# Expert combine of a soft mixture of experts: exponentials with slots on partitions, token maxima in row 0 of the tokens, sums in a 129th column

### What does this kernel compute?

```python
def _L0_ffn_ref(x, norm_g, norm_b, slot_g, slot_b, scale, slot_embeds, Wg, bg, Wu, bu, Wd, bd):
    ...
    x = _layernorm(x, norm_g, norm_b)
    se = _layernorm(slot_embeds, slot_g, slot_b) * scale
    logits = jnp.einsum('bnd,esd->bnes', x, se)
    dispatch = jax.nn.softmax(logits, axis=1)
    combine = jax.nn.softmax(logits.reshape(x.shape[0], x.shape[1], -1), axis=-1)
    slots = jnp.einsum('bnd,bnes->besd', x, dispatch)
    ...
    return jnp.einsum('bns,bso->bno', combine, eout)
...
x = x + _L0_ffn_ref(_layernorm(x, axis=-1), ...)     # the second and the fourth layer
```

### Which lines change?

The combine is written anew. A step is now 128 slots by 512 tokens with the slots on partitions: 8 steps make a chunk of 512 tokens, and 8 chunks the stage (64 steps). The logits come out with the slots on partitions, so the transposes fall away. The maxima of the tokens need logits with the tokens on partitions: one more matmul of 512 columns from the high halves for each step (8 for a chunk), reduced by VectorE. The negated maxima are turned into a row by four small matmuls and written by ScalarE into row 0 of the transposed tokens, so that the logits' matmul subtracts them. ScalarE makes each exponential twice, to fp16 and to fp32, and the slots' constant that row 0 carried comes in as the bias. The experts' output gets a column of ones behind its high half, and the 129th column of each product is the softmax's sum. The product of a step is twelve matmuls of 128 or 129 columns. The output is scaled and added by VectorE alone, and stored two tiles at a time. The removed lines of the combine stand in the listing above; of the diff, the lines that it brings are shown.

```diff
-            nc.scalar.copy(self.eo[:, :, j, 0, :], self.OB[pj][:, :, :]).then_inc(self.out_hi, 1)
+            nc.scalar.copy(self.eo[:, :, j, DM:2 * DM], self.OB[pj][:, :, :]).then_inc(self.out_hi, 1)
         if self.exists(j, 1):
             gelu(j + 1, 1 - pj, 0)
...
-            nc.vector.tensor_tensor(self.eo[:, :, j, 1, :], self.OB[pj][:, :, :], self.eo[:, :, j, 0, :], ALU.subtract)\
+            nc.vector.tensor_tensor(self.eo[:, :, j, 0:DM], self.OB[pj][:, :, :], self.eo[:, :, j, DM:2 * DM], ALU.subtract)\
                 .then_inc(self.out_lo, 1)
...
             chain(pool, tokens.zero, nc.gpsimd.memset(tokens.xn[:, :, :, 0:1], UNIT), 1)
...
+        SUBS = 4
+        NC = BATCH * SEQ // (SUBS * P)
+        STEPS = NC * SB
+        UNITS = 2 * SUBS
+        LEAD, RING, BANKS, OBANKS = 2, 4, 3, 3
+        eh, el = sb("eh", [P, RING, 512], F16), sb("el", [P, RING, 512], F16)
+        e32 = sb("e32", [P, 2, 512])
+        mx, nmx = sb("mx", [P, SUBS, 2]), sb("nmx", [P, SUBS], F16)
+        id16 = sb("id16", [P, P], F16)
+        rs = sb("rs", [P, 2, 2, 1])
+        LB = [pb(f"L{i}") for i in range(BANKS)]
+        MB = [pb(f"M{i}") for i in range(2)]
+        OB = [pb(f"O{i}") for i in range(OBANKS)]
...
+        def on_pool(n):
+            return n % 3 == 2
+        def count(which, n):
+            return sum(1 for m in range(n + 1) if on_pool(m) == which)
+        def wait_low(eng, n):
+            if on_pool(n):
+                eng.wait_ge(low_pool, count(True, n))
+            else:
+                eng.wait_ge(low_dve, count(False, n))
+        def wait_bank_read(eng, n):
+            if on_pool(n):
+                eng.wait_ge(exp_done, n + 1)
+            else:
+                eng.wait_ge(low_dve, count(False, n))
+        def tokens(ch):
+            return slice(ch * SUBS * P, (ch + 1) * SUBS * P)
+        def max_units(n):
+            return [(ch, u) for ch in range(1, NC) for u in range(UNITS)
+                    if n == max(SB * ch - 12 + u, u // 2 - LEAD)]
+        def turn_step(ch):
+            return SB * ch - 4
+        def pair_bank(ch, pair):
+            return OB[(2 * ch + pair) % OBANKS]
         @block.tensor
         def _(pe):
+            def max_logit(ch, u):
+                i, s, h = UNITS * ch + u, u // 2, u % 2
+                wait(pe, maxed, i - 1)
+                if u == 1:
+                    wait(pe, row_ready, ch)
+                tok = slice((ch * SUBS + s) * P, (ch * SUBS + s + 1) * P)
+                nc.tensor.matmul(MB[i % 2][:, :], xT[:, 0, tok], c.seh[:, h * 512:(h + 1) * 512],
+                                 start=True, stop=True).then_inc(max_logits, 1)
+            def keep_busy(times):
+                for _ in range(times):
+                    nc.tensor.matmul(OB[2][:, 0:2 * P], c.seh[:, 0:P], c.seh[:, 0:2 * P], start=True, stop=True)
+            def turn(ch):
+                pe.wait_ge(peak_ready, ch + 1)
+                for s in range(SUBS):
+                    last = nc.tensor.matmul(MB[1][0:1, s * P:(s + 1) * P], nmx[:, s:s + 1], id16[:, :],
+                                            start=True, stop=True)
+                last.then_inc(turned, 1)
+            def logit(n):
+                ch, k = n // SB, n % SB
+                bank = LB[n % BANKS]
+                if n >= BANKS:
+                    wait_bank_read(pe, n - BANKS)
+                if n == 0:
+                    pe.wait_ge(unit_row, 1)
+                if k == 0:
+                    pe.wait_ge(row_ready, ch + 1)
+                sl, tok = slice(k * P, (k + 1) * P), tokens(ch)
+                nc.tensor.matmul(bank[:, :], seC[:, sl], xT[:, 0, tok], start=True, stop=False)
+                nc.tensor.matmul(bank[:, :], c.selD[:, sl], xT[:, 0, tok], start=False, stop=False)
+                nc.tensor.matmul(bank[:, :], seC[:, sl], xT[:, 1, tok], start=False, stop=True).then_inc(logits, 1)
+            def collect(n):
+                ch, k = n // SB, n % SB
+                b, r = ch * BATCH // NC, n % RING
+                pe.wait_ge(exp_hi, n + 1)
+                for pair in range(2):
+                    bank = pair_bank(ch, pair)
+                    if k == 0:
+                        wait(pe, x_ready, 2 * ch + pair - OBANKS + 1)
+                    for q in range(2):
+                        tok = slice((2 * pair + q) * P, (2 * pair + q + 1) * P)
+                        out = bank[:, 2 * q * P:(2 * q + 1) * P + 1]
+                        nc.tensor.matmul(out, eh[:, r, tok], eo[:, b, k, DM:2 * DM + 1],
+                                         start=(k == 0 and q == 0), stop=False, skip_group_check=True)
+                        nc.tensor.matmul(out[:, 0:P], eh[:, r, tok], eo[:, b, k, 0:DM],
+                                         start=False, stop=False, skip_group_check=True)
+                    if pair == 0:
+                        wait_low(pe, n)
+                    for q in range(2):
+                        tok = slice((2 * pair + q) * P, (2 * pair + q + 1) * P)
+                        last = nc.tensor.matmul(bank[:, 2 * q * P:(2 * q + 1) * P + 1], el[:, r, tok],
+                                                eo[:, b, k, DM:2 * DM + 1], start=False,
+                                                stop=(k == SB - 1 and q == 1), skip_group_check=True)
+                    if pair == 0 and k == SB - 1:
+                        last.then_inc(pair_done, 1)
                 last.then_inc(summed, 1)
+            for u in range(UNITS):
+                max_logit(0, u)
+                keep_busy(2)
+            pe.wait_ge(id16_ready, 1)
+            turn(0)
+            keep_busy(4)
+            for n in range(-LEAD, STEPS):
+                if n >= 0 and n + LEAD < STEPS:
+                    logit(n + LEAD)
+                for ch, u in max_units(n):
+                    max_logit(ch, u)
+                if n < 0:
+                    logit(n + LEAD)
+                    continue
+                collect(n)
+                ch = n // SB + 1
+                if ch < NC and n == turn_step(ch):
+                    turn(ch)
         @block.vector
         def _(dve):
+            def peak(ch, u):
+                i, s, h = UNITS * ch + u, u // 2, u % 2
+                if u == 0:
+                    wait(dve, peak_ready, ch)
+                dve.wait_ge(max_logits, i + 1)
+                nc.vector.tensor_reduce(mx[:, s, h:h + 1], MB[i % 2][:, :], AX.X, ALU.max).then_inc(maxed, 1)
+                if u == UNITS - 1:
+                    dve.wait_ge(maxed, i + 1)
+                    wait(dve, turned, ch)
+                    nc.vector.tensor_reduce(nmx[:, :], mx[:, :, :], AX.X, ALU.max, negate=True).then_inc(peak_ready, 1)
+            def low(n):
+                dve.wait_ge(exp_done, n + 1)
+                wait(dve, summed, n - RING + 1)
+                nc.vector.tensor_tensor(el[:, n % RING, :], LB[n % BANKS][:, :], eh[:, n % RING, :], ALU.subtract)\
+                    .then_inc(low_dve, 1)
+            def finish(ch, pair):
+                if pair == 0:
+                    dve.wait_ge(pair_done, ch + 1)
+                else:
+                    dve.wait_ge(summed, SB * (ch + 1))
+                out = pair_bank(ch, pair).ap().rearrange("p (q w) -> p q w", q=2)
+                nc.vector.reciprocal(rs[:, pair, :, :], out[:, :, P:P + 1]).then_inc(inverse_ready, 1)
+                dve.wait_ge(inverse_ready, 2 * ch + pair + 1)
+                for q in range(2):
+                    t = SUBS * ch + 2 * pair + q
+                    last = nc.vector.scalar_tensor_tensor(out=xf[:, t, :], in0=out[:, q, 0:P], scalar=rs[:, pair, q, :],
+                                                          in1=xf[:, t, :], op0=ALU.mult, op1=ALU.add)
+                last.then_inc(x_ready, 1)
+            def stats(ch, pair):
+                dve.wait_ge(x_ready, 2 * ch + pair + 1)
+                for q in range(2):
+                    t = SUBS * ch + 2 * pair + q
+                    nc.vector.bn_stats(c.st[:, t, :], xf[:, t, :])
+            for u in range(UNITS):
+                peak(0, u)
+            for n in range(-LEAD, 0):
+                for ch, u in max_units(n):
+                    peak(ch, u)
+            for n in range(STEPS + 3):
+                if n < STEPS and not on_pool(n):
+                    low(n)
+                ch, k = n // SB - 1, n % SB
+                if ch >= 0 and k < 2:
+                    finish(ch, k)
+                for unit in max_units(n - 1) if n else ():
+                    peak(*unit)
+                if not store and ch >= 0 and 1 <= k < 3:
+                    stats(ch, k - 1)
+        @block.scalar
+        def _(act):
+            def row(ch):
+                act.wait_ge(turned, ch + 1)
+                nc.scalar.activation(xT[0:1, 0, tokens(ch)], MB[1][0:1, :], ACT.Copy, scale=1.0 / UNIT)\
+                    .then_inc(row_ready, 1)
+            def exponentials(n):
+                k = n % SB
```

(105 more changed lines are left out.)

### What did one profiled run look like?

The page is one execution under the profiler, slowest core; times in us unless marked ns, Lnnn a source line. Parts: engine busy times, 40 slices in busy tenths (PEclk is TensorE's granted clock), DMA queues, the critical chain, the costliest instruction groups (busy, mean ns, idle before and its releaser), DMA issues. The chain is left out here.

```text
span 937.9 us, 19033 instructions
## 1 busy us (share of the span) xinstructions
PE 835.2 (89%) x5563; PEld 562.4 (60%) x5563; DVE 675.6 (72%) x1567; ACT 580.9 (62%) x1365; POOL 423.5 (45%) x388
## 2 busy tenths in 40 slices
PE   2659999997689999899998799998689999899998
PEld 1437877776334446667776466664334446667776
DVE  5747777776766653678888499999766663678886
ACT  2847666764267767767666555542367667667665
POOL 2148888886752222401111499997752212301111
PEclk9669999999799999999999799999799999999999
DMA  5010111110000000000000000000000000000000
GB/s 148 1 34 18 52 34 34 35 49 17 1 1 1 1 1 1 2 1 0 0 0 1 0 1 0 0 0 1 0 1 1 1 1 1 2 12 18 20 20 22
DMA packets 18794, 12.48 MB, mean 13 GB/s; under 512 B 3460, under 2 KB 18232, under 8 KB 18744
## 3 DMA queue, kind: packets, MB, share of 16 engines
q1 hardware_dynamic: 16040, 9.23, 3.5%
q0 software_dynamic: 544, 2.10, 0.8%
q10 hardware_dynamic: 2160, 0.53, 0.3%
HBM read 9.76 MB, written 2.10 MB: 13 GB/s over the span
## 5 line engine op out<-in xcount | busy, mean ns | idle before, releaser
L1025 POOL TENSOR_TENSOR x_res<-x_res,moe_comb_part 128x128 f32 (+1 forms) x64 | 29.2, 456 | 211.1 <-DVE x_res L1008 211.1
L895 POOL TENSOR_TENSOR moe_disp_el<-moe_disp_e,moe_disp_eh 128x512 f16<-128x512 f32 x42 | 48.5, 1155 | 152.4 <-ACT moe_disp_e L848 152.4
L777 DVE TENSOR_REDUCE moe_disp_mx<-moe_disp_M 128x1 f32<-128x512 f32 x128 | 83.1, 685 | 37.8 <-PE moe_disp_M L670 37.8
L1045 ACT CAST moe_comb_eh<-moe_comb_T 128x512 f16<-128x512 f32 x128 | 68.7, 589 | 65.1 <-PE moe_comb_T L963 65.1
L986 DVE TENSOR_REDUCE moe_comb_nmx<-moe_comb_L 128x1 f32<-128x1024 f32 x64 | 78.3, 1224 | 32.3 <-PE moe_comb_L L953 32.3
L845 ACT ACTIVATE moe_disp_eh<-moe_disp_L 128x512 f16<-128x512 f32 x128 | 76.4, 597 | 28.9 <-PE moe_disp_L L660 28.2
L972 PE MATMUL moe_comb_O<-moe_eo,moe_comb_eh 128*128 128x256 f16 x512 | 91.2, 273 | 0.0
L974 PE MATMUL moe_comb_O<-moe_eo,moe_comb_el 128*128 128x128 f16 x512 | 87.8, 219 | 0.0
L786 DVE TENSOR_TENSOR moe_disp_el<-moe_disp_L,moe_disp_eh 128x512 f16<-128x512 f32 x86 | 58.5, 684 | 38.6 <-ACT moe_disp_L L851 38.6
L993 DVE TENSOR_TENSOR moe_comb_el<-moe_comb_T,moe_comb_eh 128x512 f16<-128x512 f32 x128 | 82.4, 685 | 2.8 <-ACT moe_comb_eh L1045 2.7
L1765 PE MATMUL att_CUM<-att_kv,upto 128*128 128x360 f32 (+1 forms) x192 | 79.0, 507 | 1.4 <-DVE att_w L1878 0.6
(11 more groups left out here) (324 smaller groups left out, 2372.2 us busy)
## 6 DMA issues: line engine op xcount, KB each, us to landing
x_res<-in_x_dram POOLq DMA_DIRECT2D x2, 1024.0 KB, 11.8
ssm_ew<-in_Wg SPq DMA_DIRECT2D x16, 128.0 KB, 2.0
ssm_ew<-in_Wu SPq DMA_DIRECT2D x16, 128.0 KB, 2.1
ssm_ew<-in_Wd SPq DMA_DIRECT2D x16, 128.0 KB, 2.2
out<-x_res SPq DMA_DIRECT2D x32, 64.0 KB, 1.6
se_nat<-in_slot_embeds ACTq DMA_DIRECT2D x1, 512.0 KB, 5.6
wp_nat<-in_in_proj_w SPq DMA_DIRECT2D x1, 384.0 KB
wout_nat<-in_out_proj_w SPq DMA_DIRECT2D x1, 128.0 KB
```

What stands on the lines that cost most here:

```text
L777: last = nc.vector.tensor_reduce(mx[:, j, c4:c4 + 1], MB[i % 2][:, :], AX.X, ALU.max).then_inc(maxed, 1)
L1045: nc.scalar.copy(eh[:, b, 4 * g:4 * g + 4, :], TB[g][:, :, :]).then_inc(hi_ready, 1)
```

### How fast was the old version?

| | |
|---|---|
| median of 3 runs | 942.2 us (940.88 to 942.61) |
| the profiled execution: its own time, its span | 939.93 us, 937.9 us |
| busy share of the span | TensorE 89%, VectorE 72%, ScalarE 62%, GpSimd 45% |
| first matmul of the combine's logits, first and second mixture layer | 396.9 us, 818.2 us |
| granted clock of TensorE, 840 to 900 us (second combine) | 1.00 |
| in the 20 us from 860: TensorE, VectorE, ScalarE busy | 20.00, 16.53, 13.69 us |

### What was predicted before the run?

TensorE was taken to bound the combine, saving about 13.5 us each; less 7.5 in front and 5 of stalls, plus about 1 from the tail, net 2 to 3 us for each of two combines: 937 us, between 924 and 951.

### What happened to the run time?

Run time went down by 1.2%.

The kernel after takes 929.88 us (928.86 to 931.41) against 941.54 us for the kernel before in the same comparison: a ratio of 0.9881, 95% interval 0.9856 to 0.9906, so 11.7 us faster. The profiled execution has a span of 927.6 us against 937.9.

What follows compares the result with a forecast made beforehand.

Steps and rivals of the forecast that it cites:

- the likeliest case: Whole kernel: 937 us, a net gain of 2 to 3 us for each of two combines; faster 0.57.
- The price of the new step: Combine on TensorE: 512-column matmuls at 0.216 us, twelve of about 128 columns at 0.056; 98 us of matmuls per combine.
- The front: Combine's start: the first chunk's eight maxima stand alone ahead of the first logits, about 7.5 us, priced from the dispatch's reductions.
- the old combine's own stalls: Combine before the change: 32 tiles at 3.49 us, 111.7 us, with no stalls added.
- three causes: New combine's stalls, 0.6 us a chunk, 5 us: VectorE close to TensorE, finishes in a burst, a maximum waiting for row 0.
- VectorE close to TensorE's pace: New combine: VectorE's lows, reductions and finish take about 11 to 12 us a chunk against TensorE's 12.3.
- burst of finishes: New combine: finishes come in a burst, one part of the stalls put at 0.6 us a chunk.
- The strongest way to the other side: New combine: VectorE with waits sets 13.8 us a chunk, each combine about 5 us longer, 952 us; slower 0.30.
- a witness for stalls: Dispatch: its 64 steps lasted 108 us, some 8 more than their matmuls, taken to bear the stalls out.
- The shorter tail: End of the combine: a shorter tail returns about 1 us.

### Why was the prediction right, and which terms were off?

The forecast was 937 us, between 924 and 951, and faster at 0.57. Measured were 929.9 us against 941.5, inside the range and on the side that was forecast, with more than twice the gain of the likeliest case (11.7 us against about 5). The range reached from a gain of 18 us to a loss of 9, so that the time lies in it says little by itself; the terms of the sum say more.

**The cause of the outcome.** The old combine kept TensorE busy without a gap, at 3.49 us for 128 tokens. For 128 tokens the new one drops transposes of 0.87 us and adds two matmuls of 512 columns, 0.43 us. With half of the transposes left out in the loop of the old combine (26 of its 32 tiles), and nothing else changed, the pace fell to 3.05 us and the kernel took 918.9 us against 939.7. With the new matmuls for the maxima issued twice the new kernel took 955.1 us, 25 us more, which is 0.2 us for each of the 128 added matmuls. So the time of both versions' main parts follows TensorE's work. In the second combine the part from the first logits to the last product went from 116.0 to 102.4 us, 13.6 less, and 8.0 us were paid back in front, where the first 512 tokens' maxima must be known before their logits. That leaves 5.7 us there and 4.4 in the first combine.

**The price of the new step was right.** For a step of 128 slots by 512 tokens 1.54 us was forecast and 1.55 came. It rested on distances between starts: 0.216 us for 512 columns, 0.056 for 128 with the weight load hidden. A written duration of a matmul (0.38 and 0.22) would have given more than 4 us. The forecast took the matmuls of a combine from 111.7 to 98 us, and the main part became 13.6 us shorter.

**The front was right in size and half right in kind.** For the first chunk's eight maxima ahead of the first logits 7.5 us was forecast, 8.0 measured. The forecast let VectorE's reductions pace it. In fact TensorE paces its middle: the granted clock is 0.52 of full speed there, the level of 1.2 GHz, and a maximum's matmul with its two fill-in matmuls takes 0.86 us while VectorE waits 0.16. With four units instead of eight the turn came 2.9 us sooner, but the clock was then still at the lower level when the first logits began, and the combine gained 1.4 us in the profile, the kernel 1.9 us by its medians. The front is thus also the time in which the clock comes back: a part of its cost would be paid at the start of the main part anyway, as in the old combine, whose first logits ran at 0.43 us a matmul.

**The term that was off: the old combine's own stalls, put at nothing.** The forecast charged the new combine with 5 us of stalls and the old one with none. In the second combine the new main part lasted 102.4 us, 4.4 above the 98 of its matmuls, so the 5 us were nearly right in size. But the old main part lasted 116.0 us, 4.3 above its 32 tiles at 3.49 us: its first logits, reduction, exponential and transposes stood in a row (about 3.5 us), and the rest was lost at its end. The two nearly cancel, and in the first combine the old main part had 3.4 us of this kind. The forecast left these 4.3 and 3.4 us out of the gain, which is more than it fell short by; a front 0.5 us longer and a tail that did not shorten took some of it back.

**The causes of the new combine's stalls were in part right.** The forecast had 0.6 us of stalls a chunk and named three causes. A wait for the row write was one, and it is real: 0.19 to 0.27 us a chunk. The turn, which the forecast priced with its matmuls alone, takes 0.40 us a chunk, of which these are 0.22; no row shows what holds it for the rest. With both a chunk lasts 13.0 us instead of 12.4, and the rest of the 4.4 us lies at the start and the end of the main part. The other two causes, VectorE close to TensorE's pace and its burst of finishes, cost nothing that can be seen. The forecast had 11 to 12 us of VectorE's work against 12.3 of TensorE's in a chunk; measured were 10.1 us in the second combine and 11.0 in the first, of 13.0. It was priced by written durations, 0.68 us for a reduction or subtraction, and in a stream the next instruction starts after 0.60. The burst of finishes left TensorE's steps at 1.54 us. With all low halves moved onto VectorE, so that it was busy for 94% of the time in the first combine and 90% in the second, the kernel took 930.1 us, no difference that can be told. The strongest way to the other side, a pace of 13.8 us a chunk set by VectorE, falls with the same mistake.

The dispatch was called as a witness for stalls because its 64 steps took 8 us more than their matmuls. But TensorE does other work between those steps, as a trace of the kernel before shows, so it was a bad witness for a loop without that work:

```profile
723.55 1.07 PE L713 MATMUL moe_disp_A<-ident,moe_disp_inv 128*128 128x128 f32 x8
```

**The shorter tail did not come.** A shorter tail was to return 1 us. From the last product to the end there were 3.7 us before and 3.6 after: the chain over three engines is gone, but the stores of two tiles land in 1.8 us instead of 1.6, and two pairs are finished one after the other.

Put together, in the second combine: 13.6 less the front's 8.0 and 0.1 more from the tail is 5.7 us, where the forecast had 2 to 3. In the first combine 4.4 us are left.

### What carries over to other kernels?

Price every engine by the distance between the starts of two instructions in a full stream, not only TensorE: here the durations made VectorE look like the next limit when it had 16% of its time free in the first combine and 22% in the second. When a stage is rebuilt, take the start of the old stage into the sum as well: compare first to last instruction, not pace times count on one side and pace plus start on the other. A scheme that needs a value ahead of its first step pays for it once per stage, here 8.0 us against the 13.6 that the main part gave; a stage of half the length would give about 7 us and still pay the 8, which is an estimate and was not run.

### What did the runs show of the hardware?

VectorE's reductions and subtractions of 128x512 from a bank of PSUM are written with 0.68 us and start 0.60 apart when they do not wait for another engine (890.66, 891.26 and 891.86 us in the kernel after). The Trainium skill, page "VectorE: DVE Perf Modes", section "The DRAIN you can't avoid", says that the next instruction does not start until the pipe has emptied, and that one which is not held starts earlier. The starts seen here agree with the second case, with 0.08 us of overlap.

The exponential to fp16 of 128x512 took 0.687 us in the combine, with a bias read from a column, and 0.597 us in the dispatch of the same kernel, without one. ScalarE was busy for 88.34 us of the 102.4 of the main part, against 75.11 for VectorE, so it had less room left than VectorE; no run put more work on it. The exponentials written in place differ alike, 0.662 against 0.582 us. The groups differ in the bias alone as far as the program goes, but no run took it away, so the cause of the difference is argued and not shown. The Trainium skill, page "ScalarE: Activation LUTs", section "What ACT_TABLE_LOAD costs", has it: a pointer operand such as a bias adds about 93 ns to an activation, and the rows of the exponentials to fp16, 0.09 apart, agree with that. The prediction did not price it, and it did not matter here, since TensorE set the pace.

```profile
L1138 ACT ACTIVATE moe_comb_eh<-moe_comb_L,sc 128x512 f16<-128x512 f32 x128 | 87.9, 687 | 22.7 <-PE moe_comb_L L1025 21.3
...
L846 ACT ACTIVATE moe_disp_eh<-moe_disp_L 128x512 f16<-128x512 f32 x128 | 76.4, 597 | 28.9 <-PE moe_disp_L L661 28.2
```
